# Target-node blocks of 256 instead of 128 in a four-layer graph network

### Which function is being tuned?

```python
h = maximum(layernorm(x), 0)
x = x + relu(segment_sum(einsum('nd,rdo->nro', h, W0)[src, type] * w, dst))            # layer 0
h = maximum(layernorm(x), 0)
z = segment_sum(relu(concat([h[src], edge_attr_64]) @ M_W.T + M_b), dst)
x = x + relu(concat([h, z]) @ U_W.T + U_b)                                              # layer 1
h = maximum(layernorm(x), 0)
x = x + segment_sum(einsum('nd,rdo->nro', h, W2)[src, type], dst)                       # layer 2
h = maximum(layernorm(x), 0)
agg = segment_sum(h[dst] + (edge_attr_16 @ We + be), src)      # edge_index is (src, dst): summed by src
out = relu(((1 + eps) * h + agg) @ W1 + b1) @ W2 + b2
x = x + layernorm(out) * gamma + beta                                                   # layer 3
```

### What does the change do?

A target block now has 256 nodes (`WIDEN = 2`), so there are 49 blocks; the tiles are rounded to 8 and not to 32, which gives 3176 tiles in 397 groups. In the gather passes the two operands of the matmul change places: the gathered rows of two tiles (128 x 128) are the weights, and their two one-hot matrices (512 columns) are streamed. The product lies turned, features by targets: the first tile's sums on partitions 0 to 63, columns 0 to 255, the second tile's on partitions 64 to 127, columns 256 to 511. VectorE adds each as 64 x 256 into `acc`, which thereby holds two halves; they are added, and turned back, by a matmul with `fold` (two stacked unit matrices) in the stages behind. In layer 0 the edge weight is multiplied into the gathered rows by ScalarE and no longer into the one-hots by VectorE; in layer 1 the term of the edge is added by VectorE, after a ScalarE copy to PSUM, and no longer by two TensorE matmuls with the unit matrix. The products of a group have one PSUM buffer where they had four. In the scatter pass each tile takes two one-hots of 128 targets and two matmuls that accumulate. The counting stage counts 25 pairs of target blocks and 22 of source blocks on VectorE (before 49 and 9), and 54 source blocks (before 80) on ScalarE.

```diff
-TILES = -(-((E + NB * (P - 1)) // P) // (G * RING)) * G * RING
+WIDEN = 2
+NS = NB // WIDEN
+TILES = -(-((E + NS * (P - 1)) // P) // G) * G
...
 LASTS = 7
+HB = 4
...
-PAIRS = NB // 2
-SD = 9
+PAIRS = -(-NS // 2)
+SD = 22
...
-        rec = nc.dram_tensor("rec", (SLOTS + SPARE * G * P, RW), F32).ap()
+        rec = nc.dram_tensor("rec", (SLOTS, RW), F32).ap()
...
+        fold = consts.take(D)
...
@@ in build
-        acc, h = b.take(NB * D), b.take(NB * D)
+        acc, h = b.take(NB * P), b.take(NB * D)
...
@@ in starts_stage
-            pad_last_tiles(sp, 0, NB // (2 * LASTS), at)
-            sp.wait_ge(s_filled, NB * 16)
+            pad_last_tiles(sp, 0, NS // LASTS // 2, at)
+            sp.wait_ge(s_filled, NS * 16)
...
-            link(v.tensor_scalar(tmp, key, 7, None, ALU.arith_shift_right))
+            link(v.tensor_scalar(tmp, key, 8, None, ALU.arith_shift_right))
...
+            link(v.tensor_tensor(fold, ident[:, 0:D], ident[:, D:P], ALU.add))
...
-                v.tensor_scalar(blkd[:, c:c + w], tps[j % 2][:, 0:w], -float(1 + P - NB), float(D),
+                v.tensor_scalar(blkd[:, c:c + w], tps[j % 2][:, 0:w], -float(1 + P - NB), float(WIDEN * D),
                                 ALU.add, ALU.mult).then_inc(s_blk, 1)
             dve.wait_ge(s_blk, len(TC) + 1)
-            link(v.tensor_scalar(tmp, key, P - 1, None, ALU.bitwise_and))
+            link(v.tensor_scalar(blkd, blkd, float((NS - 1) * WIDEN * D), None, ALU.min))
+            link(v.tensor_scalar(tmp, key, WIDEN * P - 1, None, ALU.bitwise_and))
...
@@ in message_table
-                at = slice(k * CH * D, (k + 1) * CH * D)
-                v.scalar_tensor_tensor(x[:, at], acc[:, at], 0.0, x[:, at], ALU.max, ALU.add).then_inc(s_x, 1)
+                for s in (2 * k, 2 * k + 1):
+                    at = slice(s * SUB * D, (s + 1) * SUB * D)
+                    dve.wait_ge(s_sum, s + 1)
+                    v.scalar_tensor_tensor(x[:, at], ps_a[s % 2], 0.0, x[:, at], ALU.max, ALU.add).then_inc(s_x, 1)
...
+            def fold_sums(s):
+                wait_earlier(pe, s_x, s - 1)
+                for j in range(SUB):
+                    n = s * SUB + j
+                    last = nc.tensor.matmul(ps_a[s % 2][:, j * D:(j + 1) * D], acc[:, n * P:(n + 1) * P], fold, start=True, stop=True)
+                last.then_inc(s_sum, 1)
+
+            for s in range(8):
+                fold_sums(s)
...
@@ in update_table
-                    nc.tensor.matmul(ps_t[0:D, j * P:(j + 1) * P], acc[:, n * D:(n + 1) * D], ident, start=True, stop=True)
-                    last = nc.tensor.matmul(ps_t[D:2 * D, j * P:(j + 1) * P], h[:, n * D:(n + 1) * D], ident, start=True, stop=True)
+                    last = nc.tensor.matmul(ps_t[0:D, j * P:(j + 1) * P], h[:, n * D:(n + 1) * D], ident, start=True, stop=True)
...
-                    last = nc.tensor.matmul(ps_u[s % 2][:, j * D:(j + 1) * D], ct[s % 2][:, j * P:(j + 1) * P], uw, start=True, stop=True)
+                    n = s * SUB + j
+                    nc.tensor.matmul(ps_u[s % 2][:, j * D:(j + 1) * D], acc[:, n * P:(n + 1) * P], uwa, start=True, stop=False)
+                    last = nc.tensor.matmul(ps_u[s % 2][:, j * D:(j + 1) * D], ct[s % 2][0:D, j * P:(j + 1) * P], uwh[0:D, :], start=False, stop=True)
...
@@ in parts_stage
+            for s in range(SUBS):
+                wait_earlier(pe, s_x, s - BANKS + 1)
+                for j in range(SUB):
+                    n = s * SUB + j
+                    last = nc.tensor.matmul(ps_a[s % BANKS][:, j * D:(j + 1) * D], acc[:, n * P:(n + 1) * P], fold, start=True, stop=True)
+                last.then_inc(s_fold, 1)
...
-            link(v.tensor_tensor(x, x, acc, ALU.add))
+            for s in range(SUBS):
+                at = slice(s * SUB * D, (s + 1) * SUB * D)
+                dve.wait_ge(s_fold, s + 1)
+                v.tensor_tensor(x[:, at], x[:, at], ps_a[s % BANKS], ALU.add).then_inc(s_x, 1)
+            dve.wait_ge(s_x, SUBS)
...
@@ in gather_layer
+    LANES = WIDEN * P
+    PAIR = 2 * LANES
     loads = [b.take(LG * G * RW) for _ in range(RG // LG)]
     recs = [loads[q // LG][:, q % LG * G * RW:(q % LG + 1) * G * RW] for q in range(RG)]
-    rows = [b.take(G * D) for _ in range(RG)]
-    hot = [b.take(G * P) for _ in range(SB)]
+    spare = Buffers(shared)
+    hot = [spare.take(G * LANES) for _ in range(HB - 1)] + [b.take(G * LANES)]
+    rows = [spare.take(G * D) for _ in range(RG // 2)] + [b.take(G * D) for _ in range(RG // 2)]
+    turned = b.take(P // 2, BF16)
...
+    ps = [psum[:, PAIR * u:PAIR * (u + 1)] for u in range(G // 2)]
+    iotap = psum[:, 2048:2048 + LANES]
+    iotas = iotap.rearrange("p (o w) -> p o w", o=1).to_broadcast([P, G, LANES])
+    ps_q = [psum[:, 2560 + 512 * k:3072 + 512 * k] for k in range(2)]
...
+                    wait_earlier(sp, s_mm[1], (i - 1) * RG + (k + 1) * LG)
...
-                n = i * RG + q
-                r = recs[q].rearrange("p (j w) -> p j w", w=RW)
-                lanes = r[:, :, R_DSTL:R_DSTL + 1].to_broadcast([P, G, P])
-                ones = hot[q % SB].rearrange("p (j w) -> p j w", w=P)
-                dve.wait_ge(s_ld[q // LG], i * 16 + 16)
-
-                wait_earlier(dve, s_mm, n - (SB - 1))
-                if weighted:
-
-                    wait_earlier(dve, s_hot[(q - 1) % RG], i + min(q, 1))
-                    same3 = same.rearrange("p (j w) -> p j w", w=P)
-                    v.tensor_tensor(same3, iotas, lanes, ALU.is_equal).then_inc(s_is, 1)
-                    dve.wait_ge(s_is, n + 1)
-                    v.tensor_tensor(ones, same3, r[:, :, R_W:R_W + 1].to_broadcast([P, G, P]), ALU.mult).then_inc(s_hot[q], 1)
-                else:
-                    v.tensor_tensor(ones, iotas, lanes, ALU.is_equal).then_inc(s_hot[q], 1)
+                if q % LG == 0:
+                    dve.wait_ge(s_ld[q // LG], i * 16 + 16)
+                v.tensor_tensor(hot[q % HB].rearrange("p (j w) -> p j w", w=LANES), iotas,
+                                fields(q, R_DSTL, 1).to_broadcast([P, G, LANES]), ALU.is_equal).then_inc(s_hot[q], 1)
+
+            def edge_terms(i, q):
+                dve.wait_ge(s_g[q], i * (16 * G) + 16 * G)
+                dve.wait_ge(s_q, i * RG + (q + 1))
+                v.tensor_tensor(rows[q], rows[q], ps_q[q % 2], ALU.add).then_inc(s_row, 1)
...
-                    v.tensor_tensor(block_sum, block_sum, ps[q % SB][:, j * D:(j + 1) * D], ALU.add).then_inc(s_add[j], 1)
...
+                    half = slice(j % 2 * D, j % 2 * D + D)
+                    block_sum = acc[half, bass.ds(ats[j] * (P // D), LANES)]
+                    if j % 4 == 0:
+                        dve.wait_ge(s_mm[j // 4], n1)
...
+                    v.tensor_tensor(block_sum, block_sum, ps[j // 2][half, j % 2 * LANES:(j % 2 + 1) * LANES], ALU.add).then_inc(s_add[j], 1)
+
+            def step(i, groups=RG, after=RG):
                 for q in range(groups):
-                    if groups == RG or q + AHEAD < groups:
-                        one_hots(i + (q + AHEAD) // RG, (q + AHEAD) % RG)
+                    if relu_q and q + 1 < groups + after:
+                        edge_terms(i + (q + 1) // RG, (q + 1) % RG)
                     if q:
                         add_group(i, q - 1)
                     elif not isinstance(i, int) or i:
                         add_group(i - 1, RG - 1)
+                    if q + AHEAD < groups + after:
+                        one_hots(i + (q + AHEAD) // RG, (q + AHEAD) % RG)
...
+                nc.scalar.copy(ps_q[q % 2].rearrange("p (j f) -> p j f", f=D), fields(q, R_Q, D)).then_inc(s_q, 1)
+
+            def messages(i, q):
+                act.wait_ge(s_row, i * RG + (q + 1))
+                nc.scalar.activation(rows[q], rows[q], ACT.Relu).then_inc(s_msg, 1)
+
+            def weights(i, q):
+                act.wait_ge(s_g[q], i * (16 * G) + 16 * G)
+                for j in range(G):
+                    at = slice(j * D, (j + 1) * D)
+                    last = nc.scalar.mul(rows[q][:, at], rows[q][:, at], fields(q, R_W, 1)[:, j, :])
+                last.then_inc(s_row, 1)
...
-            def add_terms(i, q):
-                n = i * RG + q
-                pe.wait_ge(s_g[q], i * (16 * G) + 16 * G)
-                wait_earlier(pe, s_msg, n - 1)
-                nc.tensor.matmul(ps_q[q % 2], ident, rows[q], start=True, stop=False)
-                nc.tensor.matmul(ps_q[q % 2].rearrange("p (j f) -> p j f", f=D), ident,
-                                 recs[q].rearrange("p (j w) -> p j w", w=RW)[:, :, R_Q:RW], start=False, stop=True).then_inc(s_sum[q], 1)
...
-                for j in range(G):
-                    last = nc.tensor.matmul(ps[q % SB][:, j * D:(j + 1) * D], hot[q % SB][:, j * P:(j + 1) * P],
-                                            rows[q][:, j * D:(j + 1) * D], start=True, stop=True)
-                last.then_inc(s_mm, 1)
+                for u in range(G // 2):
```

(76 more changed lines are left out.)

165 lines of the change are left out of this document (73 added, 92 removed).

### What does the profiler show before the change?

One profiled execution on the slowest core, in us unless ns is written; L12 is line 12 of the kernel. 1 busy time (PEld: TensorE's weight loads), 2 busy tenths in 40 slices (PEclk: granted clock), 3 DMA queues, 4 the chain that ended last, 5 costly groups with the idle time before them and its releaser, 6 DMA issues. The chain is left out here.

```text
span 22025.5 us, 196973 instructions
## 1 busy us (share of the span) xinstructions
PE 9713.1 (44%) x45757; PEld 6967.4 (32%) x45758; DVE 9017.1 (41%) x22705; ACT 2705.0 (12%) x6341; POOL 15954.0 (72%) x16948
## 2 busy tenths in 40 slices
PE   2777776433333335666666653333333111111146
PEld 1333333233333334333333433333332000000046
DVE  7777777644444443222222232222223222222246
ACT  4000000000000000000000010000000222222256
POOL 2777777777777776777777647777776777777776
PEclk7555555555555555666666665555555555555578
DMA  3333332222222222222222132222222333333366
GB/s 109 98 99 98 99 97 82 72 63 63 61 62 63 63 62 58 60 63 63 63 60 63 46 134 63 61 63 63 63 61 59 111 110 111 110 112 111 109 208 232
DMA packets 1023243, 1898.85 MB, mean 86 GB/s; under 512 B 356036, under 2 KB 464484, under 8 KB 1009716
## 3 DMA queue, kind: packets, MB, share of 16 engines
q1 hardware_dynamic: 497556, 1233.35, 17.2%
q0 software_dynamic: 513696, 661.43, 11.3%
q10 hardware_dynamic: 11904, 3.04, 0.1%
HBM read 1385.02 MB, written 511.62 MB: 86 GB/s over the span
## 5 line engine op out<-in xcount | busy, mean ns | idle before, releaser
L1124 POOL DMA_INDIRECT arena<-table,arena x6464 | 6116.1, 946 | 2340.2 <-issue 1891.1
L1236 PE MATMUL psum<-arena 128*128 128x64 f32 x19392 | 3981.9, 391 | 5145.0 <-DMA arena<-table,arena 4548.8
L1236 PEld LDWEIGHTS psum<-arena 128*128 128x128 f32 x19392 | 3909.6, 304 | 5717.8 <-issue 5717.8
L1175 DVE TENSOR_TENSOR arena<-arena,psum 128x64 f32 x9696 | 2154.3, 222 | 8056.4 <-PE psum L1236 6827.4
L707 POOL DMA_INDIRECT rec<-arena x3125 | 3008.3, 963 | 1341.6 <-issue 949.4
L1320 POOL DMA_INDIRECT rec<-arena x3232 | 3109.5, 962 | 1069.2 <-issue 975.2
L1124 POOL DMA_INDIRECT arena<-ptable,arena x3232 | 3058.1, 946 | 1086.7 <-issue 985.7
L1403 PE MATMUL psum<-arena 128*128 x3232 | 589.1, 362 | 3512.0 <-DVE arena L1350 3433.1
L484 PE MATMUL psum<-arena 128*128 128x196 bf16 (+1 forms) x4375 | 1377.9, 428 | 1270.0 <-DVE arena L615 1270.0
L1222 PE MATMUL psum<-arena 128*128 128x512 f32 x808 | 838.0, 1141 | 1620.6 <-DMA arena<-ptable,arena 1620.6
L1403 PEld LDWEIGHTS psum<-arena 128*128 128x128 bf16 x3232 | 350.2, 108 | 3750.7 <-issue 3661.2
(11 more groups left out here) (216 smaller groups left out, 11243.6 us busy)
## 6 DMA issues: line engine op xcount, KB each, us to landing
arena<-rec SPq DMA_DIRECT2D x303, 1408.0 KB
arena<-rec SPq DMA_DIRECT2D x440, 488.0 KB, 4.9
arena<-in_edge SPq DMA_DIRECT2D x625, 232.0 KB, 2.6
arena<-rec SPq DMA_DIRECT2D x404, 352.0 KB, 3.3
arena<-table,arena POOLq DMA_INDIRECT x6464, 2.4
arena<-lanes SPq DMA_DIRECT2D x101, 1024.0 KB
rec<-arena POOLq DMA_INDIRECT x6357, 2.3
table<-arena SPq DMA_DIRECT2D x196, 512.0 KB
```

Of the source, the lines that this page charges most:

```text
L1124: nc.gpsimd.indirect_dma_start(rows[q][:, j * D:(j + 1) * D], None, tab, bass.IndirectOffsetOnAxis(ap=idx[:, j, field:field + 1], axis=0)) ...
L1175: v.tensor_tensor(block_sum, block_sum, ps[q % SB][:, j * D:(j + 1) * D], ALU.add).then_inc(s_add[j], 1)
L1236: last = nc.tensor.matmul(ps[q % SB][:, j * D:(j + 1) * D], hot[q % SB][:, j * P:(j + 1) * P], rows[q][:, j * D:(j + 1) * D], start=True, ...
```

### How long did it take before?

| | |
|---|---|
| median of three runs | 22004.11 us |
| profiled execution | 22027.31 us |
| its span | 22025.5 us |
| POOL (GpSimd) busy | 15954.0 us, 72%, 16948 instructions |
| PE (TensorE) busy | 9713.1 us, 44%, 45757 instructions |
| DVE (VectorE) busy | 9017.1 us, 41%, 22705 instructions |
| ACT (ScalarE) busy | 2705.0 us, 12%, 6341 instructions |
| granted TensorE clock, mean | 0.55 of full speed |

### What did the forecast say?

GpSimd's issuing of indirect DMAs was taken to bound all three gather passes and the scatter pass. 22004 - 281 (issues) - 40 (counting) + 75 (folding, clearing, draining) = 21758 us; predicted 21,750 us, range 21,660 to 21,870 us.

### Did it help?

New time over old: 0.9914, so faster.

The changed kernel took 21841.31 us (median of five runs, 21834.19 to 21843.01), against 22008.32 us (five runs) for the kernel before: ratio 0.9914 with a 95% interval of 0.9889 to 0.9938, 167 us or 0.9% faster. It was forecast at 21,750 us, 250 us faster. The time lies inside the range of 21,660 to 21,870 us, close to its upper end.

What follows compares the result with a forecast made beforehand.

Steps and rivals of the forecast that it cites:

- this term: Four passes: 56 of 3232 tiles fewer in each saves 281 us, if GpSimd still sets the pace.
- The work behind GpSimd: TensorE, VectorE and ScalarE work per group in the passes: grows but stays below GpSimd's 10 us.
- The strongest way to a slower kernel: Gather passes: one PSUM buffer serializes matmuls and adds, passing 10 us by 0.7 us; 830 us more, about 22,580 us; slower 0.04.
- One size there: Gather passes, TensorE: four 512-column float32 matmuls of about 1.14 us per group, 4.6 us.
- Fewer counting steps: Counting stage outside the passes: 11 of 58 VectorE steps go, at 3.48 us plus waits, some 40 us saved.
- what half of the 98 padding writes is worth: Outside the passes: half of the padding writes go; left out of the sum, no size given.
- the cost between the passes: Folding matmuls before second gather and scatter passes, 38 us each less overlap, plus larger sums' clearing and draining: +75 us together.

### Why was the prediction right in its mechanism and 80 us short in its sum?

**Main cause, shown.** The change takes 56 of 3232 tiles from each of four passes that are paced by GpSimd's issue of indirect DMAs, one every 1.25 us in the gather passes and 1.27 us in the scatter pass, before and after alike. The passes became 298 us shorter. With the tile count alone put back to 3232, the changed kernel took 22079 us against 21972 us before, ratio 1.0046 (1.003 to 1.0063): the rest of the change is a loss. With nothing but 3200 tiles in the kernel before, it took 21818 us against 21980 us, the 162 us that 32 issues in four passes cost. The forecast had 281 us for this term; the 17 us on top are mostly the spacing of that execution (1.2498 against 1.2513 us), which varies as much between executions of any kernel here.

**The work behind GpSimd stayed hidden, as forecast.** VectorE went from 29% to 56% busy in the third gather pass, and GpSimd's 800 issues in 1000 us stayed 801. The strongest way to a slower kernel was that matmuls and adds, with one PSUM buffer, run one after the other and pass GpSimd's 10 us per group. They did begin to wait for each other, but per group the matmuls took 5.6 us and their waits for the adds 1.4 us (1679 / 1191), 7.0 us of GpSimd's 10, and GpSimd waited for TensorE 0.9 us in two passes. One size there was wrong without consequence. A float32 matmul stands as two entries in the trace, so its mean of 1.14 us was half a matmul; four cost 5.6 us per group at the risen clock of 0.75, not 4.6 us. The forecast didn't count on that clock. By an estimate the passes didn't need it: at a granted clock near one half the entries start 0.85 us apart, so eight take 6.8 us, 8.2 us with the same waits.

**The start was under-sized.** Fewer counting steps were put at 40 us and gave 44. The forecast left out what half of the 98 padding writes is worth. They lie on the path, at 0.8 to 1.0 us each on two queues, and gave another 27 us.

**The step that failed: the cost between the passes.** The forecast took 75 us for all of it, 38 us for each of two stages with 98 folding matmuls, less what they overlap. It was 180 us. The folding itself was sized well: without it the two stretches are 40 and 36 us shorter. Almost nothing of it is hidden: before the change TensorE was already busy 7.7 to 10 of every 10 us in most of the message-table stage. Without the folding 7 us are left in each of the two stretches: the passes' longer drain takes 4 and 2 us of them and the slower start of the scatter pass 5 us, and 3 us of the first stay open. What was missed is the update stage between the second and third gather pass, +89 us, which had no term at all although the diff changes its matmuls. It had one product per block, with sums and nodes turned side by side, and now has two products of unlike height in turn. With the old form put back this stretch took 361.7 us against 441.9 us, and the kernel 21729 us. With the two products kept but grouped by kind it took 393.2 us. So 49 of the 80 us are the alternation, the clock's part in it included, and about 31 us the second product and the rest of the new form. Each of these stretches is read from one execution, and the same stretch varies by up to 9 us between executions.

The trace shows an alternating product every 0.615 us and one among its like every 0.454 us, at the granted clock of 0.50. In the alternation weight loads take 0.50 of each 0.615 us, with a gap at every change; among their like 14 follow without one. The Trainium skill says in "TensorEngine Tiling (Array Packing)", section "Key Properties", that changing the tiling mode drains TensorE; the weights here change from 128 to 64 rows and back, and the spacing agrees with it, though no row shows the drain itself. That each alternating product adds to the result of the one before it isn't needed for the cost: in the record stage a 64-row product that adds to nothing also holds the next matmul back by 0.62 us. The same section says that different tiles can run at once: before the change the turnings of sums and nodes, which write partitions 0 to 63 and 64 to 127, start within 0.01 us of each other, and their 38.3 us of busy time are one and the same.

**How large the gain could be.** The changed kernel with the update stage's old form gained 243 us on the kernel before (21729 us in one execution, against 21972 us), about what was forecast for the change. The agreement is partly luck: in that kernel the three stretches between the passes cost 101 us where the forecast had 75, and the start gave 31 us more than forecast. But it shows that the change's own gain was held down by one stage that can be written otherwise.

**What was luck.** Had only the cost between the passes been off, the time would have been about 21,758 + 105 = 21,863 us, just inside the range. The start's 31 us and the passes' 17 us lay on the other side. Of the 80 us by which the gain fell short, the terms make up some 54; the other 25 are that the terms were read from an execution of the kernel before that lay 19 us above its median, and one of the changed kernel 6 us below.

### What carries over to other kernels?

Where one engine issues work at a fixed pace, count its issues first: the pace moved by 0.1% (1.2513 to 1.2498 us) while three other engines took on 1.6 to 2.9 ms more work, and the gain was the count times 1.25 us. Then price every stage that reads the changed layout, one by one, since the stages between the passes have no GpSimd to hide behind: here they gave back half of the gain. In a TensorE-bound stage keep matmuls of one weight height together, or put them side by side on different partitions.

### What did the runs show of the hardware that was not expected?

- The granted TensorE clock isn't given by the instructions alone. The same kernel ran its table stage at 0.50 in one execution (matmuls of 1022 ns) and at 0.93 to 1.00 in another (631 ns), with TensorE busy in nearly all of it, which is 139 us of 21,900. The two ran on different chips, and what decides it isn't shown.
- The granted clock of the third gather pass was 0.75, a mean of the two levels of 1.2 and 2.4 GHz, where it had been 0.50 throughout. GpSimd's spacing was the same at either, as TensorE wasn't the limit.
- GpSimd's indirect DMA kept its 945 to 947 ns and 0.30 us between two, with VectorE busy 29% or 56% of the time.
